# A decoder layer on one core: the last group's relu on VectorE, and a new order of steps on every engine

## What was changed

The relu of pieces 12 to 15 goes from ScalarE to VectorE, as one tensor_scalar (add b1, then max with 0) with its own semaphore. The steps of nearly all stages are others, on all engines; the three matmuls that only keep TensorE running (`keep_clock`) move from step 281 to step 307. Tile widths are the same.

```diff
 AT = {
...
-    "o_evac": (74, 135, 199, 265),
-    "o_turn": (83, 151, 210, 268),
-    "z2": (84, 148, 204, 283),
+    "o_evac": (63, 134, 195, 266),
+    "o_turn": (77, 146, 205, 271),
+    "z2": (72, 146, 205, 279),
...
-    "norm2": (93, 157, 216, 290),
-    "x2_turn": (102, 169, 229, 287),
+    "norm2": (84, 159, 219, 285),
+    "x2_turn": (95, 167, 227, 281),
...
-    "f_first": (109, 127, 141, 163, 178, 191, 205, 221, 237, 240, 255, 264, 292, 294, 298, 301),
-    "f_whole": (110, 122, 142, 157, 174, 189, 206, 222, 236, 238, 250, 264, 291, 295, 299, 304),
-    "f_frac": (115, 131, 144, 159, 179, 195, 214, 224, 243, 252, 261, 270, 293, 299, 300, 305),
-    "f_sine": (115, 134, 146, 165, 181, 197, 212, 226, 245, 248, 260, 273, 294, 298, 302, 306),
-    "f_mix": (126, 135, 154, 170, 188, 202, 216, 233, 247, 260, 263, 285, 296, 300, 304, 308),
-    "f_relu": (124, 140, 150, 172, 188, 204, 219, 235, 247, 260, 269, 278, 297, 301, 305, 309),
-    "f_second": (134, 150, 166, 182, 198, 215, 232, 246, 268, 271, 277, 289, 299, 303, 307, 313),
-    "y_evac": (177, 246, 290, 321),
-    "out_turn": (188, 254, 295, 316),
-    "z3": (187, 252, 293, 314),
-    "stats3": (191, 263, 302, 318),
-    "var3": (199, 268, 308, 323),
-    "rstd3": (195, 270, 312, 318),
-    "norm3": (212, 279, 311, 341),
-    "mask": (5, 9, 17, 25, 37, 41, 45, 49, 53, 57, 62, 65),
-    "spread": (1, 9, 17, 25, 33),
-    "spread_copy": (1, 9, 17, 25, 33),
-    "sum": (1, 33, 53, 74),
-    "rows": (5, 37, 57, 75),
+    "f_first": (101, 126, 143, 164, 173, 197, 201, 210, 235, 242, 246, 268, 299, 299, 314, 316),
+    "f_whole": (100, 121, 140, 168, 168, 191, 200, 205, 221, 240, 246, 273, 295, 299, 304, 330),
+    "f_frac": (105, 124, 162, 175, 180, 195, 205, 213, 232, 246, 249, 273, 286, 294, 304, 320),
+    "f_sine": (108, 126, 153, 174, 187, 193, 206, 214, 225, 246, 251, 274, 301, 310, 323, 337),
+    "f_mix": (121, 141, 165, 187, 192, 198, 223, 226, 238, 262, 267, 283, 301, 306, 324, 328),
+    "f_relu": (145, 158, 175, 187, 193, 202, 221, 228, 260, 275, 280, 288, 307, 315, 326, 351),
+    "f_second": (163, 194, 204, 204, 208, 224, 236, 243, 271, 273, 278, 281, 330, 336, 338, 396),
+    "y_evac": (196, 247, 292, 349),
+    "out_turn": (208, 259, 325, 457),
+    "z3": (217, 262, 371, 473),
+    "stats3": (220, 263, 386, 544),
+    "var3": (235, 264, 412, 598),
+    "rstd3": (239, 254, 397, 581),
+    "norm3": (255, 284, 468, 616),
+    "mask": (7, 9, 26, 26, 30, 40, 45, 52, 55, 59, 60, 70),
+    "spread": (10, 18, 30, 43, 49),
+    "spread_copy": (3, 9, 20, 36, 44),
+    "sum": (5, 30, 59, 77),
+    "rows": (29, 49, 75, 90),
...
-        REST = {281: 3}
+        REST = (3,)
...
+        RELU_DVE = (12, 13, 14, 15)
...
                 for m in due("f_relu", u):
-                    f_relu(m)
+                    if m not in RELU_DVE:
+                        f_relu(m)
...
+            def f_relu(m):
+
+                f = m % FB
+                dve.wait_ge(S["mix"], m + 1)
+                dve.wait_ge(S["fout"], piece_free(AR, m) + 1)
+                ts(piece(act_f, m), f_cols(turn, m), fc[:, 3 * FB + f:3 * FB + f + 1], 0.0, ALU.add, ALU.max) \
+                    .then_inc(S["relud"], 1)
...
-                pe.wait_ge(S["relu"], m + 1)
+                pe.wait_ge(S["relud" if m in RELU_DVE else "relu"], relus(m, m in RELU_DVE))
```

More of the change, by code:

```diff
@@ L55 @@
-    "z2": (84, 148, 204, 283),
-    "stats2": (84, 151, 206, 283),
-    "var2": (85, 152, 213, 285),
-    "rstd2": (87, 146, 205, 298),
-    "norm2": (93, 157, 216, 290),
-    "x2_turn": (102, 169, 229, 287),
-    "x2_high": (93, 161, 223, 282),
-    "x2_low": (99, 168, 232, 293),
-    "f_first": (109, 127, 141, 163, 178, 191, 205, 221, 237, 240, 255, 264, 292, 294, 298, 301),
-    "f_whole": (110, 122, 142, 157, 174, 189, 206, 222, 236, 238, 250, 264, 291, 295, 299, 304),
-    "f_frac": (115, 131, 144, 159, 179, 195, 214, 224, 243, 252, 261, 270, 293, 299, 300, 305),
@@ L74 @@
-    "var3": (199, 268, 308, 323),
-    "rstd3": (195, 270, 312, 318),
-    "norm3": (212, 279, 311, 341),
-    "mask": (5, 9, 17, 25, 37, 41, 45, 49, 53, 57, 62, 65),
-    "spread": (1, 9, 17, 25, 33),
-    "spread_copy": (1, 9, 17, 25, 33),
-    "sum": (1, 33, 53, 74),
-    "rows": (5, 37, 57, 75),
-    "consts": (37,),
-    "w1_low": (49,),
+    "mul_ue": (17, 69, 83),
+    "mul_uo": (15, 71, 92),
+    "mul_ve": (7, 40, 99),
+    "mul_vo": (11, 66, 92),
+    "inverse": (28, 84, 108),
+    "gelu": (17, 82, 105),
@@ new lines @@
+    "z1": (35, 88, 110),
+    "stats1": (38, 100, 111),
+    "var1": (40, 104, 114),
+    "rstd1": (44, 103, 116),
+    "norm1a": (47, 106, 144),
+    "norm1b": (43, 107, 127),
+    "xt_turn": (56, 116, 178),
+    "xt_high": (48, 114, 173),
+    "xt_low": (55, 117, 179),
+    "o_evac": (63, 134, 195, 266),
+    "o_turn": (77, 146, 205, 271),
+    "z2": (72, 146, 205, 279),
+    "stats2": (78, 152, 208, 280),
+    "var2": (81, 158, 211, 280),
+    "rstd2": (74, 150, 203, 265),
+    "norm2": (84, 159, 219, 285),
@@ new lines @@
+    "x2_turn": (95, 167, 227, 281),
+    "x2_high": (86, 159, 216, 289),
+    "x2_low": (93, 168, 225, 286),
+    "f_first": (101, 126, 143, 164, 173, 197, 201, 210, 235, 242, 246, 268, 299, 299, 314, 316),
+    "f_whole": (100, 121, 140, 168, 168, 191, 200, 205, 221, 240, 246, 273, 295, 299, 304, 330),
+    "f_frac": (105, 124, 162, 175, 180, 195, 205, 213, 232, 246, 249, 273, 286, 294, 304, 320),
+    "f_sine": (108, 126, 153, 174, 187, 193, 206, 214, 225, 246, 251, 274, 301, 310, 323, 337),
@@ L84 @@
+    "norm3": (255, 284, 468, 616),
[4 more added lines that the diff above has]
+    "rows": (29, 49, 75, 90),
+    "consts": (27,),
+    "w1_low": (12,),
+    "rest": (307,),
 }
@@ L246, in s4d_moe_ffn_decoder @@
             "oev ot z2 stats2 var2 rstd2 xn2 x2t x2h x2l "
-            "fin whole frac sine mix relu fout "
+            "fin whole frac sine mix relu relud fout "
             "yev yt z3 stats3 var3 rstd3 res resd")
@@ L301, in tiles_in @@
             return range(TG) if k == 0 else tiles_of(p)
-        FIRST = {stage: G - len(at) for stage, at in AT.items() if len(at) < G and stage not in ("consts", "w1_low")}
+        FIRST = {stage: G - len(at) for stage, at in AT.items() if len(at) < G and stage not in ("consts", "w1_low", "rest")}
         FIRST.update({"mask": MR, "spread": 3, "spread_copy": 3})
@@ L308, in due, with relus @@
             return [i + FIRST.get(stage, 0) for i, at in enumerate(AT[stage]) if at == u]
+        RELU_DVE = (12, 13, 14, 15)
+        def relus(m, dve):
+            return sum((k in RELU_DVE) == dve for k in range(m + 1))
         LAST = max(max(at) for at in AT.values())
@@ L499, in _ @@
                     low(t)
-                if u in AT["w1_low"]:
+                for _ in due("w1_low", u):
                     weight_low(2, w1_l, w1_raw, w1_h, range(1))
@@ L889, in f_frac @@
                 if m >= FB:
-                    dve.wait_ge(S["relu"], min(m - FB, FW - FB + m % FB) + 1)
+                    before = min(m - FB, FW - FB + m % FB)
+                    dve.wait_ge(S["relud" if before in RELU_DVE else "relu"], relus(before, before in RELU_DVE))
                 stt(f_cols(turn, m), f_ps(m), 0.1 * INV_TWO_PI, piece(whole, m), ALU.mult, ALU.subtract) \
                     .then_inc(S["frac"], 1)
+            def f_relu(m):
[4 more added lines that the diff above has]
+                    .then_inc(S["relud"], 1)
             def f_mix(m):
@@ L906, in _ @@
                     gate_mask(n)
-                if u in AT["consts"]:
+                for _ in due("consts", u):
                     ffn_constants()
@@ L936, in _ @@
                     f_mix(m)
+                for m in due("f_relu", u):
+                    if m in RELU_DVE:
+                        f_relu(m)
                 for m in due("f_frac", u):
@@ L944, in _ @@
                     tt(cut(fin[g % 2], p), cut(turn_ps(p), p), cut(xn2[g % 3], p), ALU.add).then_inc(S["z3"], 1)
-                if NP - 1 in due("norm3", u):
-                    normalise(fin[(G - 1) % 2], 2, NP - 1, S["resd"], tiles_of(NP - 1)[TH:])
+                for p in due("norm3", u):
+                    if p == NP - 1:
+                        normalise(fin[(G - 1) % 2], 2, p, S["resd"], tiles_of(p)[TH:])
         @block.tensor
@@ L1146, in _ @@
                     xt_turn(g)
-                if u in REST:
-                    if u == min(REST):
+                for i in due("rest", u):
+                    if i == 0:
                         pe.wait_ge(S["gated"], NM)
-                    keep_clock(h_ps[1], REST[u])
+                    keep_clock(h_ps[1], REST[i])
                 for p in due("o_turn", u):
```

## The program it belongs to

```python
x = _layernorm(x + _L0_attn_ref(x, ...))        # S4D: a convolution over 64 tokens, then gelu
x = _layernorm(x + _L0_xattn_ref(x, ctx, ids, proj_in, proj_out))
x = _layernorm(x + _L0_ffn_ref(x, W1, b1, phases, wr, wi, W2, b2))

# xattn: 8 experts of width 256, all computed, weighted by a gate summed over 64 slots
h = relu(einsum('edi,bsi->bsed', proj_in, x));  o = einsum('eid,bsed->bsei', proj_out, h)
gate = einsum('bks,bkse->bse', weights, one_hot(ensembles, E))
# ffn: width 512
hidden = x @ W1 + b1
q = hidden + (cos(theta) * wr + sin(theta) * wi) * wi * sin(theta + 0.1 * hidden) * 0.1
return relu(q) @ W2 + b2
```

## Baseline

| | |
|---|---|
| median of 3 runs | 200.12 us (198.78 to 200.12) |
| profiled execution, and its span | 199.72 us, 198.0 us |
| busy in the span: TensorE, VectorE, GpSimd, ScalarE | 170.0, 154.8, 130.9, 114.1 us |
| TensorE busy in 40:60, 60:80, 80:100, 100:120, 120:140, 140:160 | 19.31, 19.84, 18.00, 20.00, 19.59, 19.23 us |
| TensorE busy in 160:180, 180:190, 190:198 | 17.33, 6.71, 0.47 us |
| its waits from 24 to 165 us | 1.5 for z2, 0.8 for the gate, 0.7 for a mask, 0.5 for xt_h, 0.7 for others |
| granted clock of TensorE in 20:40, 40:180, 180:190 | 0.74, 1.00, 0.83 |

### One profiled run, no edit

How to read it: one execution, slowest core, us unless ns; L and a number is a source line. 1 busy time by engine, 2 the same in 40 slices (tenths; PEclk the granted TensorE clock), 3 DMA queues, 4 the chain that set the end, 5 groups by cost and what they waited for, 6 DMA issues and landing times.

```text
span 198.0 us, 2433 instructions
## 1 busy us (share of the span) xinstructions
PE 170.0 (86%) x675; PEld 109.1 (55%) x675; DVE 154.8 (78%) x357; ACT 114.1 (58%) x202; POOL 130.9 (66%) x137
## 2 busy tenths in 40 slices
PE   0696799889999999798999999999998999876720
PEld 0342535456548475564787786777876778443200
DVE  7899797379869989999686689759599868937641
ACT  5659522344543745223986734976755887587731
POOL 7799483887753999973989576867955985300202
PEclk9999757999999999999999999999999999999795
DMA  3993000007503300399993000000001000010011
GB/s 93 337 417 122 2 0 0 2 2 130 85 0 119 96 3 3 84 136 149 247 161 79 0 0 0 3 0 3 0 0 53 5 0 0 0 53 0 2 53 53
DMA packets 5501, 12.33 MB, mean 62 GB/s; under 512 B 472, under 2 KB 600, under 8 KB 5232
## 3 DMA queue, kind: packets, MB, share of 16 engines
q1 hardware_dynamic: 5488, 12.18, 24.6%
HBM read 11.09 MB, written 1.10 MB: 62 GB/s over the span
## 4 chain that ended last, share of the span: by engine, by line
PE 57%; DVE 18%; ACT 11%; issue 8%; POOL 4%; ACTq 0%; POOLq 0%; DVEq 0%
PE bank L1035 12%; PE bank L1039 11%; PE bank L1036 11%; PE bank L995 5%; PE bank L1014 4%; PE bank L1128 3%; DVE scr L883 3%; PE bank L964 3%; PE bank L975 3%; POOL hb_l L483 2%; PE bank L1043 2%; ACT tbuf L534 2%; DVE uv L792 2%; POOL rs L472 2%; DVE tbuf L792 2%
## 5 line engine op out<-in xcount | busy, mean ns | idle before, releaser
L483 POOL TENSOR_TENSOR hb_l<-scr,hb_h 128x512 fp32r<-128x512 f32 x64 | 86.7, 1375 | 23.4 <-ACT hb_h L601 23.1
L601 ACT ACTIVATE hb_h<-scr 128x512 fp32r<-128x512 f32 x64 | 39.5, 626 | 34.0 <-DVE scr L883 33.7
L883 DVE SCALAR_TENSOR_TENSOR scr<-bank,gbuf 128x512 f32<-128x512 f32 x64 | 43.0, 683 | 9.8 <-PE bank L1039 7.9
L1035 PE MATMUL bank<-xt_h,win_h 128*128 128x512 f32 x64 | 29.9, 467 | 1.4 <-DVE scr L883 0.8
L472 POOL TENSOR_TENSOR rs<-ve,nhalf 128x4 f32<-128x4 f32 x11 | 11.4, 1041 | 29.1 <-DVE ve L812 27.9
L1039 PE MATMUL bank<-xt_l,win_h 128*128 128x512 f32 x64 | 25.3, 395 | 0.0
L1035 PE MATMUL bank<-hb_h,wout_h 128*128 128x512 f32 x64 | 25.1, 393 | 0.0
L1036 PE MATMUL bank<-xt_h,win_l 128*128 128x512 f32 x64 | 25.1, 392 | 0.0
L1039 PE MATMUL bank<-hb_l,wout_h 128*128 128x512 f32 x64 | 25.1, 391 | 0.0
L1036 PE MATMUL bank<-hb_h,wout_l 128*128 128x512 f32 x64 | 25.0, 390 | 0.0
L1128 PE MATMUL bank<-acts,w_sb 128*128 128x512 f32 x32 | 17.4, 635 | 3.0 <-ACT acts L627 3.0
(11 more groups left out here) (180 smaller groups left out, 294.5 us busy)
## 6 DMA issues: line engine op xcount, KB each, us to landing
gbuf<-gates SPq DMA_DIRECT2D x6, 1024.0 KB, 12.3
xs<-in_x_dram SPq DMA_DIRECT2D x2, 512.0 KB, 5.9
gbuf<-in_w_in_dram SPq DMA_DIRECT2D x1, 1024.0 KB, 9.4
gbuf<-in_w_out_dram SPq DMA_DIRECT2D x1, 1024.0 KB, 12.7
out_dram<-scr SPq DMA_DIRECT2D x4, 256.0 KB, 2.5
gbuf<-in_gate_id_dram SPq DMA_DIRECT2D x1, 512.0 KB, 10.0
gbuf<-in_gate_w_dram SPq DMA_DIRECT2D x1, 512.0 KB, 10.8
scr<-in_w_dram SPq DMA_DIRECT2D x1, 256.0 KB, 11.8
```

The lines of the kernel that those rows point to most:

```text
L483: tt(hb_l[:, n % RING, w], gated[n % RING][:, w], hb_h[:, n % RING, w].bitcast(F32), ALU.subtract) \
L601: av(hb_h[:, n % RING, w], gated[n % RING][:, w], ACT.Copy).then_inc(S["hi"], 1)
L883: stt(gated[n % RING][:, w], h_ps[n % HR][:, w], 0.0, gate_g[g % NGB][:, e * GT + a * P:e * GT + b * P], ALU.max, ALU.mult).then_inc(S["ga ...
L1035: mm(dst, wh, vh, start=first, stop=False)
```

## Expected

TensorE bounds the expert blocks, a dependent chain the tail; 2.4 us gained less 0.3, 0.5 and 0.3 gives 1.3, plus perhaps 0.7 of waits under the blocks: 198.1 us predicted, range 195.8 to 201.2.

## Measured

Run time went down by 1.3%.

The changed kernel takes 0.9868 of the time before, with a 95% interval of [0.9837, 0.9899]; that is 2.6 us of 199.98 us (median of 20 runs before). To read that number, note that the changed kernel's 20 times lie on two levels, 196.6 to 197.6 us (7 times, mean granted clock 0.976 to 0.988) and 200.5 to 201.4 us (13 times, 0.950 to 0.956), that the ratio sets the lower level alone against all 20 times of the kernel before (198.27 to 200.64 us), and that the median of all 20 is 200.62 us. The profiled execution took 196.66 us, its span is 194.9 us.

The account below looks back on a forecast made before the run.

Parts of the forecast that it names:

- The last relu ends near 186.0 instead of 187.65 us: Tail: with the relu moved, ScalarE has 5.5 us left instead of 8.4; last relu ends near 186.0 us.
- the row of 0.44 us: Tail: nearest profiled tensor_scalar row, taken for each of four 128x512 relus on VectorE, making its work 7.5 us.
- The 1.63 us normalisation of group 2 no longer stands ahead of the y eviction: Tail, after the last relu: y eviction begins near 186.7 us instead of 189.09; 2.4 us gained in all.
- The three deductions: Tail losses: z3 of group 3 held back 0.3 us, idle matmuls ahead of piece 14 0.5, closer stores 0.3.
- Perhaps 0.7 us of the waits under the blocks: Expert blocks: perhaps 0.7 us gained from TensorE's waits, which came to 4.2 us between 24 and 165 us.
- forecast that the stretch moves by less than 1 us: Expert blocks, bound by TensorE: new order leaves its work as it is; under 1 us change either way.
- The gates of group 1 coming late: Block 16 waits 3 to 4 us for the gates' load: 203 us; slower by over 1% given 0.18.

Follow-up runs that it names:

- execution of 198.2 us: Changed kernel with the relu of pieces 12 to 15 on ScalarE again, new order kept; ratio 0.9935, this profiled execution 198.2 us.

## Looking back

### Why the prediction was right, and where it was not

The main cause of the measured 1.3% is the tail. Behind the last expert product (the second product of the last expert block) the changed kernel takes 27.3 us instead of 29.0 to the end of the span, and with the changed tail alone, the order under the expert blocks left as before, the kernel took 0.9897 [0.9842, 0.9952] of the time before, against 0.9868 for the whole change. With the changed order under the blocks alone it gained nothing (200.15 to 204.5 us, beside 198.6 to 200.0 for the kernel before; 1.2 us of it, in the one trace, a fall of the clock at the end of its tail). TensorE's clock is not where the tail's gain comes from: in the trace of before it ran at half clock from about 182 to 186 us, but in the run with the changed order under the blocks alone, whose tail is that of before, it ran there at full clock, and the last relu still began 17.92 us behind the last expert product, against 17.93.

What the ratio has beyond the tail's 1.7 us comes from which times it compares. The changed kernel's times lie on two levels, and the ratio sets the seven lower ones (196.6 to 197.6 us) against all 20 of before. The five lowest of before (198.3 to 198.8 us) are only 1.5 us longer in the mean, which is about the tail; the other 15 took 199.2 to 200.6 us, and the 13 upper times of the changed kernel, 200.5 to 201.4 us, are no gain at all. Much of what parts the levels is the clock of the opening: the first expert product came at 34.6 us in the trace of the changed kernel's lower level, at 36.8 in the trace of before (199.72 us), and at 36.85 in a trace of the changed kernel's upper level.

Point by point:

- **The last relu ends near 186.0 instead of 187.65 us** was right. Counted from the end of the last expert product it ended at 17.15 us instead of 18.65, 1.5 us earlier where 1.65 was forecast. A relu on VectorE took 0.49 us, two 0.88; the row of 0.44 us, of another operation of this kind, was a good measure. The Trainium skill's VectorE: DVE Perf Modes, section "Mode 2×_2P — use both read ports for one tensor", says that an operation with one tensor input in SBUF can use both read ports and so runs faster in fp32 than one with two. The traces agree: the relu took 0.49 us, and a multiplication of two SBUF tensors of the same size 0.68. With the relu back on ScalarE and the new order kept, the tail took 28.1 us: 0.8 us of the gain is the engine, 0.9 the order.
- **The 1.63 us normalisation of group 2 no longer stands ahead of the y eviction** was the wrong step in the sum. It was to bring 0.75 us beyond the relu's 1.65 and brought about 0.2: from the end of the last relu to the y eviction it took 1.44 us before and 1.21 after. In the trace of before the normalisation did run until 189.18 us, but the second product of the last piece on TensorE ended only at 188.83, so the eviction, at 189.09, could not have begun much earlier:

```profile
187.70 1.13 PE L1128 MATMUL bank<-acts,w_sb 128*128 128x512 f32 x2 [0.98 <-ACT acts L627]
```

  The work stood in the queue ahead of the eviction and hid under something that the eviction waited for anyway.
- **The three deductions** (0.3 us for the variance work of group 2 holding back z3 of group 3, 0.5 for the idle matmuls ahead of piece 14, 0.3 for stores closer together) were all close to zero. z3 of group 3 began 0.04 us behind its turn. The idle matmuls, and piece 14's first product behind them, ended before ScalarE was free for that piece (178.85 and 178.90 us), and with them put back at their old step the tail took the same 27.2 us. From the end of the last normalisation to the end of the span it took 2.9 us before and after. The tail was forecast at 1.3 us and measured at 1.7: a gain too large by 0.7 and deductions too large by 1.1.
- **Perhaps 0.7 us of the waits under the blocks** came out with the other sign. The waits for z2 (1.5 us) and a mask (0.7) are gone, but one of 1.9 us for the normalised tokens of group 1 is new, and two for normalised tokens ahead of turns of x2 are 1.3 and 1.0 us instead of 0.3 and 0.2. From the first expert product to the last expert product it takes 133.0 us instead of 132.2. That is not all the order's doing: with the order of before under the blocks and an opening as early as the changed kernel's (first expert product at 34.7 us), this stretch took 132.8 us, so most of the 0.8 us goes with the earlier opening and some 0.2 with the order. The forecast that the stretch moves by less than 1 us held for this execution, and not for one of 200.47 us, where it took 134.6.
- **The gates of group 1 coming late**, the way in which the time was to end slower, did not hold anything up. Their load was issued at 56.6 us instead of 44.4, and VectorE waited for no load from 60 to 110 us.
- **Not seen at all** was that the new order puts a wait of 1.9 us where TensorE had none, and that the clock can fall behind it. The rows that show how it comes about are ScalarE's, first in the kernel before and then in the changed one:

```profile
65.97 0.88 ACT L582 ACTIVATE xs<-xs,shift,rs 128x128 f32<-128x128 f32 x2
...
63.04 0.88 ACT L588 ACTIVATE xs<-xs,shift,rs 128x128 f32<-128x128 f32 x2 [4.19 <-POOL shift L481]
```

  The first normalisation of group 1 moved from step 49 to 43 of ScalarE's queue, while what it needs of the variance came only 0.8 us sooner, counted from the first expert product (28.4 us behind it instead of 29.2). ScalarE, which did not have to wait there before, stands idle at it for 4.19 us, and the high parts that TensorE needs queue up behind it. When the granted clock then falls to half for 3.4 us, as it did about 68 to 74 us in an execution of 198.2 us (0.78 in that stretch) and in one of 200.47 us (0.72), more is lost: in the first of them 1.5 us at that place and 0.6 still at the last expert product. In the execution of 200.47 us of the unaltered changed kernel both losses came together, 2.2 us in the opening and 1.6 under the blocks. Moving one multiplication on VectorE behind the variance, and nothing else, took the times above 200.4 us away (198.7 to 199.5, and 195.9). That the wait is shortened is not why, for it stayed at 1.8 us; why the clock holds there is not settled.

So the forecast of 198.1 us was close (0.9868 of 199.98 is 197.3) with a right mechanism in the tail, one term of it mis-sized, deductions that cancelled that, and a blind spot under the blocks. That the total came so near was in part luck: the 0.7 us forecast under the blocks did not come, and the clock of the opening, which the forecast did not count, made up for it in the times that the ratio uses.

### What to carry to other kernels

When all steps of a kernel are laid out anew, compare it in stages, from event to event, with the granted clock of each stage beside the time: here a gain of 1.7 us in the tail, 0.8 to 2.4 us more under the blocks and 2.2 us of clock in the opening lay in one number, and the changed tail alone was as good at its best as the whole change (196.7 and 196.6 us), with no time of its four above 198.5. A stretch that begins earlier because of the clock may also wait more, so the order is best judged between runs with the same opening. Work that stands ahead of a critical step in a queue costs only what reaches beyond the other things that this step waits for. An operation put early into an in-order queue is no gain when its input isn't as much earlier: look for the longest idle time of each engine ahead of one operation (4.19 us here), and at what stands behind it.

### What the runs showed of the hardware

The opening's clock differs from execution to execution of the same instructions: from 20 to 36 us it was 0.68, 0.90 and 1.00 in these traces (0.68 and 0.90 in two executions of the changed kernel), and 36.5 to 36.9 us to the first expert product went with 0.68, 34.6 to 34.7 with the other two. The Trainium skill's TensorE: Matmul & The Clock Gate, section "What's actually happening", says that the gate keeps its own time and does not start anew with a kernel, so that where it acts varies from run to run. These traces agree. A wait of TensorE of 1.8 to 1.9 us in the middle of dense work was followed by a fall of the clock to half for 3.4 us in two of the six traces that have it, and in the other four the clock stayed at 1.00.

On VectorE the same multiplication of two SBUF tensors took 1.75 us while GpSimd's subtraction of two SBUF tensors ran until 60.52 us, and 0.68 us in the kernel where it was moved by one place, behind the end of a subtraction (63.27 us). First the rows of the changed kernel, then that of the other:

```profile
57.55 2.97 POOL L489 TENSOR_TENSOR hb_l<-scr,hb_h 128x512 fp32r<-128x512 f32 x2 [0.20 <-ACT hb_h L607]
58.10 1.30 DVE L779 SCALAR_TENSOR_TENSOR gbuf<-gbuf 128x512 f32<-128x512 int32 x1
59.32 1.75 DVE L799 TENSOR_TENSOR tbuf<-tbuf,ki 128x512 f32<-128x512 f32 x1
...
63.28 0.68 DVE L799 TENSOR_TENSOR tbuf<-tbuf,ki 128x512 f32<-128x512 f32 x1
```

In the changed kernel it ended 0.55 us behind the subtraction. The Trainium skill's SBUF — State Buffer, section "SBUF: two separate sides", says that VectorE with two SBUF inputs and GpSimd share one pair of ports that the first to start holds for its whole instruction. The rows agree. Which operation of VectorE a new order puts beside which of GpSimd is therefore part of its price.
